# First stage of a graph network kernel: small norm and score operations moved off VectorE, and the opening loads signalled apart

**Profiler page.** The page is one execution under the profiler, slowest core; times in us unless marked ns, Lnnn a source line. Parts: engine busy times, 40 slices in busy tenths (PEclk is TensorE's granted clock), DMA queues, the critical chain, the costliest instruction groups (busy, mean ns, idle before and its releaser), DMA issues.

```text
span 1856.1 us, 32119 instructions
## 1 busy us (share of the span) xinstructions
PE 1794.6 (97%) x8984; PEld 1497.8 (81%) x8984; DVE 1526.5 (82%) x4498; ACT 913.4 (49%) x1978; POOL 719.1 (39%) x717
## 2 busy tenths in 40 slices
PE   6999999999999999999999999999999999999995
PEld 6999999997678888788888877678878888878773
DVE  5999999997478888888888876588888888888876
ACT  4777777775344444454444434344444444444432
POOL 5888888886123222233222222122222322222321
PEclk8999999999999999999999999999999999999997
DMA  2333323336357767666766766266677666676745
GB/s 94 106 113 113 124 103 123 113 125 192 87 125 157 176 150 169 153 175 157 166 164 159 165 145 168 72 171 159 158 167 175 158 165 166 151 167 156 167 131 137
DMA packets 440865, 270.21 MB, mean 146 GB/s; under 512 B 288368, under 2 KB 362864, under 8 KB 440816
## 3 DMA queue, kind: packets, MB, share of 16 engines
q1 hardware_dynamic: 440816, 269.63, 57.4%
HBM read 168.83 MB, written 100.73 MB: 145 GB/s over the span
## 4 chain that ended last, share of the span: by engine, by line
PE 42%; issue 13%; DVE 8%; DMA 6%; POOL 3%; SPq 2%; ACT 1%; POOLq 0%; DVEq 0%; ACTq 0%
PE l_ring L1507 15%; PE l_ring L1549 9%; PE wide L1586 9%; PE l_ring L1553 7%; DMA half_blocks<-l_turned 2%; DMA norm_rows<-l_rn 2%; POOL l_xT L1075 2%; PE l_ring L1532 1%; DMA l_rows<-norm_rows 1%; DVE l_uT L1226 1%; DVE l_turned L1360 1%; SPq L976 1%; DVE l_t_l L1434 1%; PE l_ring L1628 1%; POOL l_rstd L1063 1%
## 5 line engine op out<-in xcount | busy, mean ns | idle before, releaser
L1507 PE MATMUL l_ring<-l_wvo,l_xT 128*128 128x512 f32 x1536 | 361.2, 391 | 1.4 <-DVE l_v L1226 1.4
L1070 POOL TENSOR_TENSOR l_kT<-l_kT 128x512 fp32r<-128x512 f32 x64 | 82.7, 1293 | 713.7 <-ACT l_kT L1143 713.7
L1507 PEld LDWEIGHTS l_ring<-l_wvo,l_xT 128*128 128x128 f32 x1536 | 289.3, 189 | 63.3 <-DVE l_v L1226 3.1
L1107 ACT ACTIVATE l_uT<-l_ring 128x512 fp32r<-128x512 f32 x256 | 150.5, 595 | 247.1 <-PE l_ring L1553 246.4
L1586 PE MATMUL wide<-l_uT,l_xT 128*128 128x512 f32 x1024 | 237.3, 389 | 0.0
L1586 PEld LDWEIGHTS wide<-l_uT,l_xT 128*128 128x128 f32 x1024 | 192.2, 188 | 40.0
L1226 DVE TENSOR_TENSOR l_uT<-l_ring,l_uT 128x512 fp32r<-128x512 f32 x256 | 167.8, 677 | 57.0 <-ACT l_uT L1107 53.2
L1507 PE MATMUL l_ring<-l_v,l_kT 128*128 128x512 f32 x768 | 189.5, 396 | 18.4 <-issue 12.6
L680 PE MATMUL wide<-a_y,a_e 128*128 128x258 f32 x1536 | 193.8, 285 | 1.5 <-POOL a_e L320 1.5
L680 PEld LDWEIGHTS wide<-a_y,a_e 128*128 128x128 f32 x1536 | 189.3, 191 | 1.8 <-POOL a_e L320 1.7
L1507 PEld LDWEIGHTS l_ring<-l_v,l_kT 128*128 128x128 f32 x768 | 147.1, 192 | 50.4 <-issue 13.0
(11 more groups left out here) (138 smaller groups left out, 3272.7 us busy)
## 6 DMA issues: line engine op xcount, KB each, us to landing
l_x_tr<-out_x SPq DMA_DIRECT2D x128, 256.0 KB, 4.8
half_blocks<-l_turned SPq DMA_DIRECT2D x256, 128.0 KB, 2.8
l_halfT<-half_blocks SPq DMA_DIRECT2D x64, 512.0 KB, 5.1
l_s<-out_x SPq DMA_DIRECT2D x32, 1024.0 KB, 5.7
out_x<-l_s SPq DMA_DIRECT2D x64, 512.0 KB, 6.2
a_x_in<-in_x SPq DMA_DIRECT2D x32, 512.0 KB, 3.3
a_x_res<-in_x SPq DMA_DIRECT2D x32, 512.0 KB, 4.3
out_x<-a_yout SPq DMA_DIRECT2D x32, 512.0 KB, 2.8
```

The source lines that it names most:

```text
L1070: nc.gpsimd.tensor_tensor(lo, kT[:, b].rearrange("p q x t -> p x q t"), hi.bitcast(F32), ALU.subtract).then_inc(kT_ready, 1)
L1107: nc.scalar.activation(target(name, par)[HI], ring[:, order.bank(name)], ACT.Copy).then_inc(hi_ready, 1)
L1507: ins = nc.tensor.matmul(ring[:, bank], lhs(l, k), rhs(r, k), start=(n == 0), stop=(n == 3 * len(ks) - 1))
```

**Starting point.**

- time, median of 3 runs: 1842.88 us (1842.31 to 1843.52)
- profiled execution, its own time: 1857.89 us
- its span: 1856.1 us
- PE busy over the span: 1794.6 us, 97%
- DVE busy: 1526.5 us, 82%
- ACT busy: 913.4 us, 49%
- POOL busy: 719.1 us, 39%
- 100 to 150 us (first stage): PE, DVE, ACT, POOL busy: 49.50, 47.14, 38.07, 44.02 us of 50
- 0 to 25 us: PE, DVE, ACT, POOL busy: 11.01, 11.79, 8.92, 8.87 us of 25

**Reference program.**

```python
# x: (32, 256, 512), adj: (256, 256)
# L0: additive attention over the 512 columns of each batch
q = einsum('c,bcn->bn', wq, x);  k = einsum('c,bcn->bn', wk, x)
scores = q[:, None, :] + k[:, :, None]
att = softmax(where(scores > 0, scores, 0.01 * scores), axis=-1)
agg = einsum('bcn,bmn->bcm', x, att)
L0 = relu(einsum('oc,bcm->bom', adj, agg) + bm[None, :, None])
# L1: L1 = einsum('bnf,nm->bmf', x, adj * adj) + bias
# L2, L3: kernel similarity layers, 512x512 weights, 256x256 kernels per batch
x = layernorm(x + L0(x));  x = layernorm(x + L1(x))
x = layernorm(x + L2(x));  x = layernorm(x + L3(x))
```

**Modification.** In every turn of the first stage, the sums of variance and epsilon and the negated mean (`ve`, `nmean`) are made by POOL with `tensor_tensor` and constant tiles `eps` and `minus`, where DVE made them with `scalar_tensor_tensor` and the tile `zeros`. The shifts of the scores (`kpos`, `qs`) are made by ACT as `Relu` and `Identity` with a bias, with one more small operation for the negated maximum, where DVE made them. POOL and ACT then wait for DVE's `mv_ready` and `qmax_ready` themselves. Ahead of the first turn, the four loads of constants signal three semaphores in place of one, and DVE waits for each where it is used; the split of batch 0's rows is cut in two halves, of which POOL makes the first low part and DVE the second, after its constants for `y`.

```diff
@@ -157,7 +157,8 @@
         nbm = sb("nbm", [P, NC])
         biasb = sb("biasb", [P, N])
         nhalf = sb("nhalf", [P, NC])
-        zeros = sb("zeros", [P, NN])
+        eps = sb("eps", [P, NC])
+        minus = sb("minus", [P, NC])
         spare = sb("spare", [P, 1])
         x_in = sb("x_in", [P, NC, N])
...
@@ -272,10 +278,11 @@
                 sp.dma_start(nodes(out[n]), yout[:]).then_inc(y_stored, 16)
             load_x(0)
-            sp.dma_start(adjq[:, :, 0:C], nodes(adjT)).then_inc(const_loaded, 16)
-            sp.dma_start(cols[:], columns).then_inc(const_loaded, 16)
-            sp.dma_start(adjn[:], nodes(adj)).then_inc(const_loaded, 16)
-            sp.dma_start(biasb[:], bias.partition_broadcast(P)).then_inc(const_loaded, 16)
+            sp.dma_start(adjq[:, :, 0:C], nodes(adjT)).then_inc(adjT_loaded, 16)
+            sp.dma_start(cols[:], columns).then_inc(adjT_loaded, 16)
+            sp.dma_start(adjn[:], nodes(adj)).then_inc(adj_loaded, 16)
+            sp.dma_start(biasb[:], bias.partition_broadcast(P)).then_inc(bias_loaded, 16)
+            sp.wait_ge(first_lo, 1)
             for m in (1, 2):
                 sp.wait_ge(x_lo, m)
@@ -305,7 +312,9 @@
         @block.gpsimd
         def _(pool):
             nc.gpsimd.memset(nhalf[:], -0.5).then_inc(nhalf_ready, 1)
-            pool.wait_ge(nhalf_ready, 1)
+            nc.gpsimd.memset(eps[:], LN_EPS).then_inc(nhalf_ready, 1)
+            nc.gpsimd.memset(minus[:], -1.0).then_inc(nhalf_ready, 1)
+            pool.wait_ge(nhalf_ready, 3)
             for i in range(2):
                 nc.gpsimd.memset(y2[i][:, HI, :, C:YW].bitcast(F32), 1.0).then_inc(ones_ready, 1)
@@ -322,8 +331,10 @@
             def first_rstd(m):
+                pool.wait_ge(mv_ready[0], NC * m + NC)
+                pool.wait_ge(hop_lo, NC * m)
+                nc.gpsimd.tensor_tensor(ve[:, 0], mv[:, 0, :, 1], eps[:], ALU.add).then_inc(ve_ready, 1)
                 pool.wait_ge(ve_ready, m + 1)
-                pool.wait_ge(hop_lo, NC * m)
                 nc.gpsimd.tensor_tensor(rstd[:, 0], ve[:, 0], nhalf[:], ALU.pow).then_inc(rstd_ready, 1)
             def s0_low(m, par, c):
@@ -333,10 +344,13 @@
             def second_scalars(m):
-                pool.wait_ge(moments_ready, 2 * m + 2)
+                pool.wait_ge(mv_ready[1], NC * m + NC)
                 pool.wait_ge(y_ready, NC * m)
+                nc.gpsimd.tensor_tensor(ve[:, 1], mv[:, 1, :, 1], eps[:], ALU.add).then_inc(ln_step, 1)
+                nc.gpsimd.tensor_tensor(nmean[:], mv[:, 1, :, 0], minus[:], ALU.mult).then_inc(ln_step, 1)
+                pool.wait_ge(ln_step, 4 * m + 1)
                 nc.gpsimd.tensor_tensor(rstd[:, 1], ve[:, 1], nhalf[:], ALU.pow).then_inc(ln_step, 1)
-                pool.wait_ge(ln_step, 2 * m + 1)
+                pool.wait_ge(ln_step, 4 * m + 3)
                 nc.gpsimd.tensor_tensor(nmr[:], nmean[:], rstd[:, 1], ALU.mult).then_inc(ln_step, 1)
             def turn(n, par, before, earlier, earliest, coming, later):
@@ -355,7 +369,8 @@
                 if coming:
                     e_low(n + 1, 1 - par, 2)
-            split_x(0)
+            pool.wait_ge(first_hi, 1)
+            nc.gpsimd.tensor_tensor(x2[:, LO, 0], x_in[:, 0], x2[:, HI, 0].bitcast(F32), ALU.subtract).then_inc(x_lo, 1)
             split_x(1)
             for c in range(3):
                 e_low(0, 0, c)
@@ -375,15 +390,18 @@
             def y_high(m, par, c):
                 act.wait_ge(y_full, NN * m + c + 1)
-                if c == 0:
-                    act.wait_ge(shifted, 2 * m)
                 nc.scalar.activation(qk[:, :, c], ring[:, Y_BANK[c], C:YW], ACT.Copy).then_inc(qk_copied, 1)
                 nc.scalar.activation(y2[par][:, HI, c, 0:C], ring[:, Y_BANK[c], 0:C], ACT.Copy).then_inc(y_hi, 1)
             def exponentials(m):
-                act.wait_ge(shifted, 2 * m + 1)
+                act.wait_ge(qmax_ready, m + 1)
+                nc.scalar.activation(kpos[:], qk[:, 1], ACT.Relu, bias=qmax[:]).then_inc(kpos_ready, 1)
+                nc.scalar.activation(nqmax[:], qmax[:], ACT.Copy, scale=-1.0).then_inc(nqmax_ready, 1)
+                act.wait_ge(kpos_ready, m + 1)
                 nc.scalar.activation(kexp[:], kpos[:], ACT.Exp, scale=SLOPE - 1.0).then_inc(exp_ready, 1)
-                act.wait_ge(shifted, 2 * m + 2)
+                act.wait_ge(nqmax_ready, m + 1)
+                nc.scalar.activation(qs[:], qk[:, 0], ACT.Identity, bias=nqmax[:]).then_inc(qs_ready, 1)
+                act.wait_ge(qs_ready, m + 1)
                 nc.scalar.activation(ea[:], qs[:], ACT.Exp).then_inc(exp_ready, 1)
                 nc.scalar.activation(eb[:], qs[:], ACT.Exp, scale=SLOPE).then_inc(exp_ready, 1)
@@ -413,7 +431,7 @@
                                          scale=rstd[:, 0, c:c + 1]).then_inc(hop_hi, 1)
             def second_norm(m, par):
-                act.wait_ge(ln_step, 2 * m + 2)
+                act.wait_ge(ln_step, 4 * m + 4)
                 act.wait_ge(y_stored, 16 * m)
                 for c in range(NC):
                     nc.scalar.activation(yout[:, c], s1[par][:, c], ACT.Identity, bias=nmr[:, c:c + 1],
@@ -444,7 +462,9 @@
                 if coming:
                     e_high(n + 1, 1 - par, 2)
-            x_high(0)
+            act.wait_ge(x_loaded, 16)
+            nc.scalar.activation(x2[:, HI, 0], x_in[:, 0], ACT.Copy).then_inc(first_hi, 1)
+            nc.scalar.activation(x2[:, HI, 1], x_in[:, 1], ACT.Copy).then_inc(x_hi, 1)
             for c in range(NN):
                 y_high(0, 0, c)
             x_high(1)
@@ -467,15 +487,17 @@
                 ins.then_inc(const_step, 1)
                 dve.wait_ge(const_step, steps[0])
-            nc.vector.memset(zeros[:], 0.0).then_inc(zeros_ready, 1)
-            dve.wait_ge(const_loaded, 16 * 4)
+            dve.wait_ge(adjT_loaded, 32)
             for i in range(2):
                 step(nc.vector.tensor_copy(adjq[:, :, C + i], cols[:, i]))
             step(nc.vector.tensor_copy(adjq2[:, HI, :, 0:YW], adjq[:]))
             nc.vector.tensor_tensor(adjq2[:, LO, :, 0:YW], adjq[:], adjq2[:, HI, :, 0:YW].bitcast(F32),
                                     ALU.subtract).then_inc(adjq_ready, 1)
+            dve.wait_ge(x_hi, 1)
+            nc.vector.tensor_tensor(x2[:, LO, 1], x_in[:, 1], x2[:, HI, 1].bitcast(F32), ALU.subtract).then_inc(first_lo, 1)
             step(nc.vector.tensor_scalar(nbm[:], cols[:, 2], -1.0, None, ALU.mult))
+            dve.wait_ge(adj_loaded, 16)
             step(nc.vector.tensor_tensor(hop[:], adjn[:], adjn[:], ALU.mult))
             for c in range(NC):
                 ins = nc.vector.tensor_tensor(hop[:, c, c * P:(c + 1) * P], hop[:, c, c * P:(c + 1) * P], ident[:],
@@ -484,7 +506,7 @@
                     step(ins)
             ins.then_inc(hop_ready, 1)
             dve.wait_ge(hop_ready, 1)
-            dve.wait_ge(zeros_ready, 1)
+            dve.wait_ge(bias_loaded, 16)
             def y_low(m, par, c):
                 bank = Y_BANK[c]
@@ -501,11 +523,6 @@
                 dve.wait_ge(q_full, m + 1)
                 nc.vector.tensor_reduce(qmax[:], kbank[:, 0:P], AX.X, ALU.max).then_inc(qmax_ready, 1)
-                dve.wait_ge(qmax_ready, m + 1)
-                nc.vector.scalar_tensor_tensor(out=kpos[:], in0=qk[:, 1], scalar=qmax[:], in1=zeros[:],
-                                               op0=ALU.add, op1=ALU.max).then_inc(shifted, 1)
-                nc.vector.scalar_tensor_tensor(out=qs[:], in0=qk[:, 0], scalar=qmax[:], in1=zeros[:],
-                                               op0=ALU.subtract, op1=ALU.add).then_inc(shifted, 1)
             def e_max(m, c, first=False):
@@ -551,21 +568,14 @@
                 nc.vector.memset(spare[:], 0.0)
                 for c in range(NC):
                     nc.vector.bn_aggr(mv[:, which, c], stats[:, which, c]).then_inc(mv_ready[which], 1)
-                dve.wait_ge(mv_ready[which], NC * m + NC)
             def first_moments(m):
                 dve.wait_ge(rstd_ready, m)
                 moments(0, m)
-                nc.vector.scalar_tensor_tensor(out=ve[:, 0], in0=mv[:, 0, :, 1], scalar=LN_EPS, in1=zeros[:, 0:NC],
-                                               op0=ALU.add, op1=ALU.add).then_inc(ve_ready, 1)
             def second_moments(m):
-                dve.wait_ge(ln_step, 2 * m)
+                dve.wait_ge(ln_step, 4 * m)
                 moments(1, m)
-                nc.vector.scalar_tensor_tensor(out=ve[:, 1], in0=mv[:, 1, :, 1], scalar=LN_EPS, in1=zeros[:, 0:NC],
-                                               op0=ALU.add, op1=ALU.add).then_inc(moments_ready, 1)
-                nc.vector.scalar_tensor_tensor(out=nmean[:], in0=mv[:, 1, :, 0], scalar=-1.0, in1=zeros[:, 0:NC],
-                                               op0=ALU.mult, op1=ALU.add).then_inc(moments_ready, 1)
             def hop_low(m):
                 for c in range(NC):
@@ -736,6 +746,7 @@
```

(14 more changed lines are left out.)

**Forecast.** TensorE was taken to set the pace (busy 49.50 of 50 us where the change acts). 2 us from the opening off 1842.9 us, and up to 1 us from the turns, gave 1840.6 us, range 1837.5 to 1844.5.

**Outcome.** Change in run time: -0.20%.

The change takes 1840.17 us (median of 20 runs, 1837.69 to 1843.95) against 1843.89 us for the kernel before (20 runs beside it). The ratio is 0.9980, interval 0.9973 to 0.9987: 3.7 us, or 0.2%, faster.

What follows compares the result with a forecast made beforehand.

Steps and rivals of the forecast that it cites:

- The turns keep their 13.5 us: First stage's turns: length stays 13.5 us, at most 0.05 us gained each, DVE's lost 1.9 us mostly becoming waiting for TensorE.
- The small operations on POOL: In each turn: three short operations moved to POOL, near 0.6 us together, where it idles 29.8 us in 17 turns.
- The two pieces of the opening: Before the turns: earlier constants leave about 1 us; the first shift by ACT gives about 1 us that counts.
- the sum: Whole kernel: 2 us from the opening off 1842.9 us, and up to 1 us from the turns.
- The way to the other side: In 32 turns: POOL's operations overlap DVE's hop weights or delay hop and kexp by 0.3 us each, giving about 1850 us.

**Why the time came as predicted, and for another reason.**

The main cause of the measured gain is not in the stage that was changed. It is the place of VectorE's code in the second stage: the change takes 37 instructions out of VectorE's program ahead of that stage's two loops, and VectorE's stops behind the ends of these loops get shorter. Behind the first end (near 1080 to 1090 us) VectorE stood still for 6.1 us in the second trace of the kernel before, and for 3.4 and 3.1 us in the two traces of the change; behind the second (near 1775 us) for 5.4 us before, and for 1.1 us in both traces of the change. Between the same two matmuls around the first end TensorE needed 44.0 us before and 43.0 and 42.2 us after, and around the second end 37.1 us before and 32.6 us after, so that the larger part of the gain, 4.5 us, is made at the second.

Two runs show from both sides that the place alone moves the time. The kernel before with a single memset added to VectorE's program, done while it waits for its first load, kept its opening and its turns and measured 0.9974 of before (0.9958 to 0.9990, six runs); TensorE took 39.9 us around the first end. The whole change with 37 memsets added, which puts the loops' ends back to their old place, kept its earlier opening and measured 1.0007 (0.9997 to 1.0016); TensorE took 43.2 us around the first end and 35.1 us around the second, where VectorE stood for 3.6 us. Both additions bring the same unused tile, so the tile is not what moves the time. The second stage took 1371.4 to 1372.4 us in the traces of the three kernels that measured as before, and 1367.6 to 1369.8 us in the other seven traces; only the very first trace of before, 13 us longer there than its second, stands outside.

That VectorE waits there for its own instructions is argued from the traces and not shown by a run: in all seven traces with a stop near 1080 to 1090 us, an 8 KB transfer on one instruction queue ended 1.0 to 1.5 us before VectorE went on.

Point by point:

- "The turns keep their 13.5 us" was right. VectorE lost 1.9 us of work a turn, the 1113 ns sum behind a POOL operation among it, and waits nearly that much longer for TensorE (in 17 turns 14.4 us for the end of the attention and 15.1 us for the spread of q's maximum). TensorE's waits on it stayed at 3.2 us in 17 turns. With the old opening the changed turns had no lead over the first trace of before at 58 us nor at 207 us.
- The small operations on POOL were priced at 0.2 us each. The first was (202 ns); two of them took 344 and 439 ns, while VectorE ran its two-input operation on the hop weights. POOL waited there before, and still waits 18.3 us in 17 turns, so nothing followed in the turns.
- The two pieces of the opening were seen as predicted: TensorE starts 0.99 us earlier, and the first shift's 2.12 us become 0.30 us, of which 1.12 us go to a wait for the second rows. In the traces of the change the spread of kexp in the fourth turn is 1.8 and 3.0 us earlier than in the second trace of before.
- The step that failed is the sum, which took those 2 us of the opening for the whole change of the time and let the second stage, whose code is untouched, keep its own. The gain that was forecast there is not to be seen in the times: the first shift by ScalarE alone measured 0.9996 (0.9987 to 1.0005). Between kernels whose VectorE loops end at the same place, the early opening changed little: the kernel before with the whole early opening measured 0.9970 against 0.9974 with one idle memset instead; with the early loads and row halves alone 0.9976 against 0.9978 with three memsets; and the change with 37 memsets 1.0007 of before. That is 0.7 and 0.4 us less and 1.3 us more, each uncertain by 2 to 4 us. In the traces the lead is lost on the way: the second stage began 1.5 us earlier on average in the five traces with the early opening than in the five without (470.2 against 471.7 us), and at the same matmul near 1066 us, still ahead of the first loop's end, the averages were 1066.5 and 1066.6 us.
- That the predicted 1840.6 us met 1840.17 us was luck: a shorter second stage came in place of the earlier opening, 1368.4 and 1368.5 us in the two traces of the change against 1371.6 us in the second trace of before.
- The way to the other side (POOL's new operations delay hop and kexp in each turn) did not happen: the spread of kexp kept its distance of 13.5 us.

What stays open: where between 470 and 1066 us the lead of 1.5 us goes; the times themselves don't resolve it. It isn't settled either why a place of 901 or 903 instructions has no stop behind the first loop's end and one of 900 has the longest. In the trace with one memset more, the instruction transfers ran 4.2 us earlier than in the second trace of before (the first at 1074.94 against 1079.10 us), and nothing here shows why. And the change also costs something in the second stage: from the `wide` matmuls near 1789 us to the next products TensorE took 38.4 to 38.6 us in the four traces with the changed turns, the one with 37 memsets among them, and 35.8 to 36.1 us in the six others. So of the 5.5 and 6.4 us that its two traces gain at the loops' ends, 2.8 and 2.7 us go again. VectorE waits 3.4 to 3.5 us there for a transfer of data (`half_blocks`), against about 1 us in the others. As the 37 memsets don't take it away, it is not VectorE's place; the change also lengthens POOL's and ACT's programs, and no run tests whether it is theirs.

**What to carry to other kernels.**

- A gain of 0.2% is not yet a gain of the edit. Where a program has loops, an edit also moves all code behind it; add one idle instruction to the kernel before, put back as idle instructions what the edit took out, and see whether the time moves as far.
- Compare the length of the stages that were not touched. A stop named "issue" on one engine right behind a loop, with an instruction transfer that ends about 1 us before it does, is a sign that the place of the code matters. Look at every loop's end: here the second gave more than the first.
- Work taken from an engine that waits for TensorE in every turn goes into that wait, though the engine is 94% busy (47.14 of 50 us).

**What the runs showed of the hardware.**

- One added VectorE instruction of about 0.06 us made the program about 4 us shorter (1839.29 us, median of six runs, against 1843.16 us beside it).
- Counting each loop once, VectorE's stop came ahead of instruction 932 of its program in the kernel before and with 37 memsets on the change, both with the loop's end at 900. With the first shift alone by ScalarE, whose loop ends at 898, it came between the second and the third of the same transposes, again at 932. So there the stop keeps to a place in the program and not to an operation. In the kernels whose loop ends at 863 and 864 it came at 923 and 924, ahead of one and the same operation, so that 932 is no rule. An 8 KB transfer on an instruction queue ended 1.0 to 1.5 us ahead of VectorE's next operation in all seven traces. The Trainium skill, page "Runtime: NRT & Kernel Launch", section "Instruction fetch mechanics", says that an engine's instructions are streamed in blocks, and that a taken branch to a target outside the window that is held brings a stall for the fetch. The traces agree with the streaming in blocks (transfers of 8 KB and 16 KB on the two instruction queues); the stop here is another case, 32 to 60 instructions behind a branch that was not taken.
- The granted clock makes the opening of one program differ. Between 20 and 25 us it was 0.58 in the first trace of before and 0.50, the 1.2 GHz level, in the second, after TensorE had been idle for most of the 5 us ahead; the fourth turn came at 58.08 and 58.96 us. The two traces of the change differ by 1.2 us (0.84 and 0.55). A lead of 2 us read from one trace of each is uncertain by about 1 us for that reason.
- The sum of the first norm took 1113 ns and ended at 203.28 us, POOL's operation that ran at the same time at 203.26 us; the same form without such a neighbour took 161 ns. The Trainium skill, page "SBUF — State Buffer", section "SBUF: two separate sides", has VectorE operations with two inputs in SBUF and POOL's share a pair of ports that one holds for its whole instruction; the trace agrees.
